# Vision attention: scores and ticks on one ring of three pairs of banks

## What was changed

Scores and ticks no longer have banks of their own. All uses of a pair are put into one list in the order in which TensorE issues them, and the use at place k takes pair k mod 3. Before it writes, TensorE waits until the use three places earlier has been emptied: by the maximum, if that was a tick, by the exponential, if it was a score. The order of the work on each engine stays, and so does unit 0's choice of pairs for its ticks.

```diff
@@ -2449,8 +2449,15 @@
          out_ready, den_ps, rec_ready, out_ps, g_ready, g_split, hi_ready, lo_ready, fold_ps, g_in, fsum_in) = (m.sem("vl_" + n) for n in (
              "group_ps", "moved", "ones_ready", "tick_ps", "max_done", "hl_ready", "flip_ps", "mt_ready", "scores", "probs", "values",
              "summed0", "summed1", "out_ready", "den_ps", "rec_ready", "out_ps", "g_ready", "g_split", "hi_ready", "lo_ready", "fold_ps", "g_in", "fsum_in"))
-        A = [m.ps[:, 2 * i:2 * i + 2, :] for i in (2, 0, 1)]
-        S = [m.ps[:, 2 * i:2 * i + 2, :] for i in range(2)]
+        PAIRS = [m.ps[:, 2 * i:2 * i + 2, :] for i in (2, 0, 1)]
+        order = [("tick", n) for n in range(VTICKS)]
+        for n in range(VUNITS * VSTEPS):
+            u, j = divmod(n, VSTEPS)
+            order.append(("score", n))
+            for when in (j in FIRST_TICK, j == MID_TICK, j in LAST_TICK):
+                if when and u + 1 < VUNITS:
+                    order.append(("tick", sum(what == "tick" for what, _ in order)))
+        place = {use: k for k, use in enumerate(order)}
         PV, X = m.ps[:, 6, :], m.ps[:, 7, :]
         scale = 1.0 / float(np.sqrt(P))
         n_vals = -(-KT // 4)
@@ -2462,6 +2469,9 @@
 
         def chunk(c):
             return c * HALF, min(HALF, VSTEPS * P - c * HALF)
+
+        def pair_of(use):
+            return PAIRS[place[use] % 3]
 
         def odd_sums(n):
 
@@ -2506,16 +2516,22 @@
                             ins = nc.tensor.matmul(out[:, k * P:(k + 1) * P], qimg[:, t * P:(t + 1) * P], pair[:], start=True, stop=True)
                     ins.then_inc(group_ps, 1)
 
+                def emptied(use):
+
+                    if place[use] >= 3:
+                        what, n = order[place[use] - 3]
+                        if what == "tick":
+                            pe.wait_ge(max_done, n + 1)
+                        else:
+                            pe.wait_ge(probs, n + 1)
+
                 def tick(u, n):
                     s, (lo, w), qt = u * VTICKS + n, chunk(n // 4), n % 4
                     layer, hf = divmod(u, 2)
-                    slot = A[s % 3] if u == 0 else A[0]
+                    slot = pair_of(("tick", s))
                     if u == 0 and s == 2:
                         pe.wait_ge(fsum_in, 2)
-                    if u == 0 and s >= 3:
-                        pe.wait_ge(max_done, s - 2)
-                    elif u:
-                        pe.wait_ge(max_done, s)
+                    emptied(("tick", s))
                     if hf == 0 and qt == 0:
                         pe.wait_ge(lo_ready, layer * VCHUNKS + n // 4 + 1)
                     if n == 0:
@@ -2537,14 +2553,14 @@
 
                 def score(u, j):
                     n, (layer, hf) = u * VSTEPS + j, divmod(u, 2)
-                    if n >= 2:
-                        pe.wait_ge(probs, n - 1)
+                    slot = pair_of(("score", n))
+                    emptied(("score", n))
                     k = rows(j)
                     sides = range(1) if j == VSTEPS - 1 else range(2)
                     for r in sides:
-                        nc.tensor.matmul(S[n % 2][0:k, r, :], ones2[64 * r:64 * r + 64, 0:k], mt[64 * r:64 * r + 64, :], start=True, stop=False)
+                        nc.tensor.matmul(slot[0:k, r, :], ones2[64 * r:64 * r + 64, 0:k], mt[64 * r:64 * r + 64, :], start=True, stop=False)
                     for r in sides:
-                        ins = nc.tensor.matmul(S[n % 2][0:k, r, :], keys[layer][64 * r:64 * r + 64, j * P:j * P + k],
+                        ins = nc.tensor.matmul(slot[0:k, r, :], keys[layer][64 * r:64 * r + 64, j * P:j * P + k],
                                                g[64 * r:64 * r + 64, hf, :], start=False, stop=True)
                     ins.then_inc(scores, 1)
 
@@ -2659,7 +2675,7 @@
                             act.wait_ge(summed0, n - VPROBS + 1)
                             act.wait_ge(summed1, odd_sums(n - VPROBS + 1))
                         w = 1 if j == VSTEPS - 1 else 2
-                        nc.scalar.activation(prob[0:k, n % VPROBS, 0:w, :], S[n % 2][0:k, 0:w, :], ACT.Exp, scale=scale).then_inc(probs, 1)
+                        nc.scalar.activation(prob[0:k, n % VPROBS, 0:w, :], pair_of(("score", n))[0:k, 0:w, :], ACT.Exp, scale=scale).then_inc(probs, 1)
                         if u and j == 1:
                             out_copy(u - 1)
                 out_copy(VUNITS - 1)
```

## The program it belongs to

```python
for Wa, ba in ((W_att0, b_att0), (W_att1, b_att1)):
    kv = bitnet_linear(image_embeds, Wa, ba)
    k = jnp.concatenate([kv, kv], axis=-1)
    scores = jnp.einsum('bse,bpe->bsp', fused, k) * inv_sqrt_e
    attn = jax.nn.softmax(scores, axis=-1)
    fused = fused + 0.1 * jnp.einsum('bsp,bpe->bse', attn, k)
```

## Baseline

| what | value |
|---|---|
| median of three runs | 1779.43 us (1778.61 to 1783.91) |
| profiled execution, its own time | 1774.48 us |
| profiled execution, span | 1772.7 us |
| busy PE, DVE, ACT, POOL | 93%, 84%, 69%, 16% of the span |
| busy PE in unit 0 (1324 to 1404 us) | 75.23 of 80 us, clock 0.97 |
| busy PE in unit 1 (1404 to 1484 us) | 72.68 of 80 us, clock 1.00 |
| busy PE in unit 2 (1487 to 1565 us) | 70.68 of 78 us, clock 0.98 |
| busy PE in unit 3 (1565 to 1630 us) | 65.00 of 65 us, clock 1.00 |
| one maximum of a tick on DVE (L2674) | 1224 ns in the units' stretch |
| one sum on DVE (L2697) | 875 ns there, about 710 in the steps with ticks |

### One profiled run, no edit

One profiled execution on the slowest core, in us unless ns is written; L12 is line 12 of the kernel. 1 busy time (PEld: TensorE's weight loads), 2 busy tenths in 40 slices (PEclk: granted clock), 3 DMA queues, 4 the chain that ended last, 5 costly groups with the idle time before them and its releaser, 6 DMA issues. The chain is left out here.

```text
span 1772.7 us, 33420 instructions
## 1 busy us (share of the span) xinstructions
PE 1657.2 (93%) x13206; PEld 529.9 (30%) x13206; DVE 1481.0 (84%) x1791; ACT 1218.8 (69%) x2136; POOL 278.1 (16%) x250
## 2 busy tenths in 40 slices
PE   6989999999999999999999988999789989898698
PEld 3332222222222222222222223335432323232343
DVE  6789999999999999999999868694676677775645
ACT  3319999999999999999999995653353323233422
POOL 2310000000000000000000011605344434346000
PEclk9659999999999999999999998999889999999699
DMA  4204010020010200201130002120100000000010
GB/s 104 26 7 50 11 21 11 2 30 2 9 23 2 29 3 2 30 2 16 16 85 1 2 1 96 36 72 1 47 1 1 1 1 1 1 21 1 6 34 26
DMA packets 23717, 36.79 MB, mean 21 GB/s; under 512 B 6508, under 2 KB 18382, under 8 KB 22783
## 3 DMA queue, kind: packets, MB, share of 16 engines
q1 hardware_dynamic: 23560, 34.65, 10.3%
HBM read 22.55 MB, written 0.52 MB: 13 GB/s over the span
## 5 line engine op out<-in xcount | busy, mean ns | idle before, releaser
L1275 DVE TENSOR_REDUCE at_mx_sb<-ps 128x2 f32<-128x992 f32 (+1 forms) x832 | 922.1, 1181 | 17.9 <-PE ps L1071 15.6
L1260 ACT ACTIVATE ca_prob_sb<-ps 128x512 f32<-128x512 f32 x1632 | 883.4, 598 | 33.3 <-PE ps L1113 21.6
L1128 PE MATMUL ps<-ca_prob_sb,ca_vs_sb 128*32 128x256 f32 (+1 forms) x6320 | 526.8, 399 | 11.0 <-ACT ca_ao_sb L1212 7.3
L1071 PE MATMUL ps<-ca_ks_sb,ca_qs_sb 48*128 48x496 bf16 (+1 forms) x1664 | 322.7, 385 | 4.8 <-DVE at_mx_sb L1275 3.6
L1113 PE MATMUL ps<-ca_qs_sb,ca_ks_sb 50*128 50x512 bf16 x1632 | 315.6, 388 | 0.0
L2662 ACT ACTIVATE vl_prob_sb<-ps 128x1024 f32<-128x1024 f32 x104 | 104.8, 1008 | 200.5 <-PE ps L2547 194.6
L1128 PEld LDWEIGHTS ps<-ca_prob_sb,ca_vs_sb 128*32 128x32 f32 x6320 | 127.3, 108 | 338.3 <-ACT ca_prob_sb L1260 177.0
L1113 PEld LDWEIGHTS ps<-ca_qs_sb,ca_ks_sb 50*128 50x128 bf16 x1632 | 76.7, 93 | 327.4 <-ACT ca_prob_sb L1260 314.1
L2674 DVE TENSOR_REDUCE vl_mx_sb<-ps 128x2 f32<-128x1024 f32 (+1 forms) x112 | 126.2, 1146 | 54.4 <-PE ps L2525 53.9
L2779 POOL TENSOR_TENSOR vl_total_sb<-vl_total_sb,vl_prob_sb 128x512 f32<-128x512 f32 x96 | 135.3, 1409 | 155.4 <-ACT vl_prob_sb L2662 152.4
L1349 POOL CAST at_hl_sb<-at_top_sb 128x8 bf16<-128x8 f32 x16 | 3.0, 190 | 892.2 <-DVE at_top_sb L1282 892.2
(11 more groups left out here) (510 smaller groups left out, 1392.9 us busy)
## 6 DMA issues: line engine op xcount, KB each, us to landing
ca_ks_sb<-im_work_sb SPq DMA_DIRECT2D x14, 306.0 KB
mi_weights_sb<-m_w SPq DMA_DIRECT2D x16, 256.0 KB, 3.1
ca_ks_sb<-im_work_sb SPq DMA_DIRECT2D x14, 204.0 KB
im_work_sb<-ctx_T SPq DMA_DIRECT2D x1, 2401.5 KB, 13.4
mi_even_sb<-c_even SPq DMA_DIRECT2D x1, 2048.0 KB, 9.0
mi_anchors_sb<-c_odd SPq DMA_DIRECT2D x1, 2048.0 KB, 8.0
mi_anchors_sb<-c_odd_back SPq DMA_DIRECT2D x1, 2048.0 KB, 7.7
ca_ao_sb<-ctx_rows SPq DMA_DIRECT2D x3, 576.0 KB, 12.1
```

What stands on the lines that cost most here:

```text
L1071: ins = nc.tensor.matmul(A[s % 2][:, h, 0:width], x.qs[64 * h:64 * h + SPLIT_ROWS, g, hf * HALF + qt * P:hf * HALF + (qt + 1) * P], x.ks[g ...
L1128: ins = nc.tensor.matmul(PV[32 * k:32 * k + 32, cols], vs[:, v:v + 32], x.prob[:, (n0 + 2 * (t % 2) + h) % PROBS, cols], start=t < 2 and p ...
L1260: nc.scalar.activation(x.prob[:, n % PROBS, :], score_bank(u, e), ACT.Exp, scale=scale).then_inc(probs, 1)
L1275: nc.vector.tensor_reduce(mx[:, u % 2].rearrange("p (h t) c -> p h t c", h=2)[:, :, qt, c:c + 1], A[s % 2][:, :, 0:width], AX.X, ALU.max). ...
```

## Measured

Run time went down by 1.3%.

The kernel with the ring takes 1756.37 us (median of 4 runs, 1750.99 to 1759.79), the kernel before in the same comparison 1781.29 us (4 runs, 1778.61 to 1783.91). The ratio is 0.987, 95% interval 0.985 to 0.9891: 1.3% faster, 24.9 us by the medians. The profiled execution after took 1750.99 us with a span of 1749.2 us, 23.5 us less than the span before.

The account below looks back on a forecast made before the run. TensorE was taken to bound the mixed steps, with gaps where ticks wait for maxima; of at most 21 us (51 times 0.41 us), 17 us was taken as gained, giving 1,762.5 us, range 1,756 to 1,770.

Parts of the forecast that it names:

- one wait: Vision attention, ticks of units 1 to 3: waiting for the preceding tick's maximum costs 17.1 us of idle TensorE, 51 times.
- Where nothing was to be gained: Unit 3, without ticks: gains nothing, since its scores and values already follow each other without a gap.
- The new waits: Dense steps: exponentials are done in time; a score waiting for a tick, the tightest case, has about 0.3 us to spare.
- the forecast's danger: Scores waiting on VectorE's maxima: some 80 ticks each 0.3 us late lose 24 us, about 1,786 us; slower 0.03.
- VectorE's margin: Two dense steps: VectorE needs some 5.3 us against TensorE's roughly 6.1 us, so TensorE stays the limit.
- a ceiling of 21 us: Ticks that wait for a maximum: at most 51 times 0.41 us, 21 us, comes back.
- the deduction of 4 us: Early in a unit, VectorE late after the update: some wait stays, so 17 us is taken of at most 21 us.

## Looking back

### Why the prediction was right, and what it missed

**What was gained is one wait.** The forecast was that the gain would be the wait of a tick (a group of products of which VectorE takes the maximum) for the maximum of the tick before, forced by the single pair of banks that the ticks of units 1 to 3 had. (The work has four units; the ticks for a unit run among the scores of the unit before.) That is shown. With that wait put back into the ring the kernel took 1783.18 us, against 1780.07 for the kernel before and 1756.37 for the ring. With the scores' old wait, for the exponential two scores back, put back instead it took 1753.44 us. And the kernel before, its banks untouched, took 1754.77 us once the maxima read half their columns and so, in the settled steps, ended before the next tick was due. From the kernel before to the ring, TensorE's idle time in this wait went from 17.1 us to 1.0 us. The Trainium skill, "Perfetto Trace Analysis", section Matmuls, advises that independent groups of products rotate through PSUM banks so that the emptying of one overlaps the products of the next. The traces agree: the tick starts at 1433.50 while the maximum of the tick before runs until 1433.85.

**Where nothing was to be gained.** Unit 3, which has scores but no ticks, was held to gain nothing from a third pair, since its products already followed each other without a gap. It takes 67.26 us up to the same product before and after.

**The new waits.** The forecast was that exponentials would be done in time, and that a score waiting for the maximum of the tick three uses before it would be the tightest, with some 0.3 us to spare. In the settled steps that holds: the maximum ends at 1427.80, and the score that takes its pair starts at 1428.09.

```profile
1426.57 1.23 DVE L2690 TENSOR_REDUCE vl_mx_sb<-ps 128x2 f32<-128x1024 f32 x1 [0.35 <-PE ps L2541]
...
1428.09 0.38 PE L2561 MATMUL ps<-vl_mt_sb,vl_ones_sb 64*128 64x512 bf16 x2
```

But where VectorE comes late, after the update early in a unit, a score does wait for a maximum, once in unit 1 and once in unit 2. It shows as 0.91 us of idle and delays the score by 1.07 us from start to start. It is the forecast's danger, at a size that costs 2.1 us in all.

**VectorE's margin.** It was put at 5.3 us of work in two dense steps against 6.1 us of TensorE. Two steps take 6.07 us, and TensorE stays the limit; that half maxima on top of the ring bring no measurable gain agrees.

**The step that failed is the size.** The prediction had a ceiling of 21 us, 51 waits of 0.41 us, and took 17 us of it, on the ground that some of the wait would stay where VectorE is late after the update. The spans differ by 23.5 us and the medians by 24.9, and 1756.37 us lies only 0.4 us inside the lower end of the range of 1,756 to 1,770. What failed is the deduction of 4 us: where VectorE is late, more than two regular waits came back, not less. Unit 1 shows it, from starts of instructions. There 13 ticks come 0.41 us sooner after their score's key product (5.4 us), and two in the step with three ticks come 0.38 us sooner each (0.8 us). Where VectorE is late, the first tick to wait comes 2.40 us sooner (3.26 us after its key product before, 0.86 after) and the next one 0.08 us sooner (1.27 before, 1.19 after), but the score behind that one comes 1.07 us later. This makes 7.6 us, against 7.68 measured. So the late stretch, the ground for the deduction, gave back 1.4 us, where two regular waits would have given 0.8: the single pair stopped TensorE there for 2.2 us until one maximum was done, while the ring lets it run on until the pairs come round. Counted like this unit 0, with 15 ticks of the first kind, two of the second and no late stretch, gets 7.0 us back and unit 2 as much as unit 1, 22.2 us in all; the ceiling of 21 us was about 1 us too low, and the deduction is the larger part of the miss.

These are the late tick in unit 1 of the kernel before with its score's key product, and one of the two ticks that wait in the step with three, from its timeline:

```profile
1421.45 1.04 PE L2547 MATMUL ps<-vl_g_sb,vl_spare_sb 64*128 64x512 f32 x4
1424.71 0.61 PE L2525 MATMUL ps<-vl_spare_sb,vl_g_hi_sb 64*128 64x512 bf16 x4 [2.22 <-DVE vl_mx_sb L2674]
...
1454.51 0.60 PE L2525 MATMUL ps<-vl_spare_sb,vl_g_hi_sb 64*128 64x512 bf16 x4 [0.32 <-DVE vl_mx_sb L2674]
```

And this is the same tick with its key product in the kernel after, where it does not wait, then the next tick and the score behind it, which share what is left:

```profile
1414.73 1.04 PE L2563 MATMUL ps<-vl_g_sb,vl_spare_sb 64*128 64x512 f32 x4
1415.59 0.61 PE L2541 MATMUL ps<-vl_spare_sb,vl_g_hi_sb 64*128 64x512 bf16 x4
...
1420.28 0.61 PE L2541 MATMUL ps<-vl_spare_sb,vl_g_hi_sb 64*128 64x512 bf16 x4 [0.17 <-DVE vl_mx_sb L2690]
...
1422.01 0.39 PE L2561 MATMUL ps<-vl_mt_sb,vl_ones_sb 64*128 64x512 bf16 x2 [0.91 <-DVE vl_mx_sb L2690]
```

The idle column understates the cost as well: a regular wait shows as 0.25 us of idle and is worth 0.41 us, since a product that does not have to wait starts before the modelled end of the one ahead of it (1432.64 plus 1.02 is 1433.66; the next starts at 1433.50).

About 1.6 us of the difference between the two profiles belongs to the profiled execution before: its unit 2 took 86.10 us where unit 1 took 84.45, at a mean granted clock of 0.98 against 1.00. That is told under the last heading, and neither the ceiling nor the deduction has a term for it. That the medians differ by 1.4 us more than the spans is within the spread of the runs.

### What to carry to other kernels

When two streams of products share an engine and one of them has a single buffer, compare the time from a product's start to the end of its emptying with the time until that buffer's next use: here 0.86 + 1.23 = 2.09 us and a release against 1.73 us, and the difference, 0.41 us, is paid at every use that follows so soon. A ring over all buffers in issue order cures it without more memory, when the other stream can spare its own second buffer, as the scores could here; check each use against the third before it, above all where the emptying engine is busy with something long. Price a wait by the distance between starts with and without it, not by the idle column, and count the few long waits by themselves.

### What the runs showed of the hardware

**Sums on VectorE and GpSimd in each other's way.** Sums on VectorE grew longer with the ring, from 818 to 931 ns in the mean of unit 1, with the same operands. The timeline of the kernel after shows two kinds:

```profile
1428.75 1.27 POOL L2795 TENSOR_TENSOR vl_total_sb<-vl_total_sb,vl_prob_sb 128x512 f32<-128x512 f32 x1 [3.08 <-ACT vl_prob_sb L2678]
1429.43 1.13 DVE L2713 TENSOR_TENSOR vl_total_sb<-vl_total_sb,vl_prob_sb 128x512 f32<-128x512 f32 x1
...
1430.47 1.27 POOL L2795 TENSOR_TENSOR vl_total_sb<-vl_total_sb,vl_prob_sb 128x512 f32<-128x512 f32 x1 [0.46 <-ACT vl_prob_sb L2678]
1430.49 1.21 DVE L2690 TENSOR_REDUCE vl_mx_sb<-ps 128x2 f32<-128x1024 f32 x1
...
1431.62 0.68 DVE L2713 TENSOR_TENSOR vl_total_sb<-vl_total_sb,vl_prob_sb 128x512 f32<-128x512 f32 x1
```

A sum that starts while GpSimd's sum runs (until 1430.02) ends 0.54 us after it and takes 1.13 us; the one at 1431.62 starts only 0.12 us before the next GpSimd sum ends (1431.74), ends 0.56 us after it, and takes 0.68 us. In the kernel before with half maxima one that started 0.15 us into GpSimd's sum took 1.67 us, and ended 0.55 us after it. Over the four units of the kernel before, all 75 VectorE sums that start inside a GpSimd sum end 0.54 to 0.55 us after it. The other way, 36 of the 37 GpSimd sums that start inside a VectorE sum end 1.12 to 1.14 us after it, and take 1.39 to 1.78 us; of the other 59 GpSimd sums 54 take 1.26 to 1.28 us. The Trainium skill, "SBUF — State Buffer", section Who interferes with whom, says that a VectorE instruction with two inputs in SBUF contends with a GpSimd instruction that reads SBUF, the later one waiting. The traces agree, and the maximum, which reads PSUM alone, kept its 1.21 us beside the next GpSimd sum. The stretch cost no time here, since TensorE set the pace: it shows no idle time from 1424 to 1434.

**A stretch at the lower clock after the longest wait.** In unit 2 of the profiled execution before, TensorE stood idle for 2.22 us until 1509.16, and then the eight value products at 1510.28 took 3.22 us, where the like ones in unit 1 take 1.94 (1425.46):

```profile
1425.46 1.94 PE L2559 MATMUL ps<-vl_prob_sb,vl_vals_sb 128*64 128x512 f32 x8
...
1510.28 3.22 PE L2559 MATMUL ps<-vl_prob_sb,vl_vals_sb 128*64 128x512 f32 x8
```

The granted clock from 1500 to 1515 was 0.89, which means that part of it ran at the lower of the two levels. The same wait of 2.22 us in unit 1 was followed by no such fall (1.00 from 1420 to 1435). With the ticks' old wait put back into the ring it is the other way about: after 2.31 us of idle in unit 1 the eight value products took 3.05 us, at a granted clock of 0.83 from 1430 to 1440, and after the same 2.31 us in unit 2 the clock stayed at 1.00 (1515 to 1530). So two of four such waits were followed by a fall, and the unit with it is about 1.5 us longer than its twin in both kernels (86.10 against 84.45, 87.42 against 85.97). The ring and the three other kernels without a wait of this length have 1.00 in units 1 and 2. That the ring prevents the fall is suggested by this and not shown, as each kernel has one profiled execution.
